# Fewer routing operations on VectorE, and a norm moved to a later place in the step

### Which function is being tuned?

```python
h = tok(x)                                    # embedding, causal conv of 2 taps, relu: (32, 256, 128)
h = h + attn(layernorm(h))                    # 8 heads of 16, relative position bias, softmax
h = h + ffn(layernorm(h))

def ffn(hidden, gate_weight, w1, w2):         # 16 experts, F = 512
    gate_logits = x @ gate_weight.T
    top_vals, top_idx = jax.lax.top_k(gate_logits, 2)
    routing_w = softmax(top_vals)
    mask = any(top_idx == arange(E))
    h = silu(einsum('td,efd->tef', x, w1))
    h_sum = einsum('tef,te->ef', h, mask)     # summed over all tokens of an expert
    h_mean = h_sum / maximum(counts, 1)
    y_mean = einsum('ef,edf->ed', h_mean, w2)
    return einsum('tk,tkd->td', routing_w, y_mean[top_idx])
```

### Which lines change?

- The logits are no longer copied from PSUM: `max` and `max_index` read them there.
- The two comparisons with the expert numbers become one, written as bf16 straight into `chosen_all`, which GpSimd filled by a copy before.
- The gap of the two largest logits is computed by GpSimd in place of VectorE.
- The region's start is added by TensorE, with two more matmuls of ones with `region_parts` in the group that sums the ranks (four matmuls of 32 columns in place of four of 16); VectorE's addition goes.
- The reduction to slots writes int32 itself; the cast goes.
- The first norm `xn` (n+4) moves from behind the score of head 5 half 0 to between the halves of head 7. The second norm `xn2` (n-2) moves behind the score of head 1 half 0 and the slots.

```diff
-        def route_logits(v, b):
+        def route_largest(v, b):
             if b.live:
                 v.wait_ge(S["logit_mm"], b.n + 1)
-                v.tensor_copy(logits[:, :, :].rearrange("p t e -> p (t e)"), logit_ps).then_inc(S["route_dve"], 1)
-        def route_largest(v, b):
-            if b.live:
-                v.wait_ge(S["route_dve"], ROUTE * b.n + 1)
+                wait(v, S["gap_done"], b.n)
                 settled(v, S["vector_passed"], b)
                 for t in range(NT):
                     v.max(largest[:, t, :], logits[:, t, :]).then_inc(S["route_dve"], 1)
@@ -339,25 +335,34 @@
         def route_index(v, b):
             if b.live:
-                v.wait_ge(S["route_dve"], ROUTE * b.n + 1 + NT)
+                v.wait_ge(S["route_dve"], ROUTE * b.n + NT)
                 settled(v, S["vector_passed"], b)
                 for t in range(NT):
                     v.max_index(largest_at[:, t, :], largest[:, t, :], logits[:, t, :]).then_inc(S["route_dve"], 1)
+        def chosen_of(b):
+            return chosen_all[:, :, bass.ds(NT * b.n, NT), :]
         def route_choice(v, b):
+            if b.live:
+                v.wait_ge(S["route_dve"], ROUTE * b.n + 2 * NT)
+                wide = [P, TOP_K, NT, E]
+                at = largest_at[:, :, 0:TOP_K].rearrange("p t k -> p k t").unsqueeze(3).broadcast_to(wide)
+                ex = expert_f[:, :].unsqueeze(1).unsqueeze(1).broadcast_to(wide)
+                v.tensor_tensor(chosen_of(b), ex, at, ALU.is_equal).then_inc(S["route_dve"], 1)
+        def route_gap(g, b):
+            if b.live:
+                g.wait_ge(S["route_dve"], ROUTE * b.n + 1 + 2 * NT)
+                settled(g, S["pool_passed"], b)
+                g.tensor_tensor(gap_all[:, bass.ds(NT * b.n, NT)].unsqueeze(2), largest[:, :, 1:2],
+                                largest[:, :, 0:1], ALU.subtract).then_inc(S["gap_done"], 1)
+        def route_mask(v, b):
             if b.live:
                 v.wait_ge(S["route_dve"], ROUTE * b.n + 1 + 2 * NT)
-                for k in range(TOP_K):
-                    at = largest_at[:, :, k:k + 1].broadcast_to([P, NT, E])
-                    ex = expert_f[:, :].unsqueeze(1).broadcast_to([P, NT, E])
-                    v.tensor_tensor(chosen[b.par][:, k, :, :], ex, at, ALU.is_equal).then_inc(S["route_dve"], 1)
-                v.tensor_tensor(gap_all[:, bass.ds(NT * b.n, NT)].unsqueeze(2), largest[:, :, 1:2],
-                                largest[:, :, 0:1], ALU.subtract).then_inc(S["gap_done"], 1)
-        def route_mask(v, b):
-            if b.live:
-                v.wait_ge(S["route_dve"], ROUTE * b.n + 1 + 2 * NT + TOP_K)
-                v.tensor_tensor(mask[b.par][:, :, :], chosen[b.par][:, 0, :, :], chosen[b.par][:, 1, :, :],
+                v.tensor_tensor(mask[b.par][:, :, :], chosen_of(b)[:, 0, :, :], chosen_of(b)[:, 1, :, :],
                                 ALU.add).then_inc(S["route_dve"], 1)
         def route_count(v, b, tile):
@@ -372,29 +377,21 @@
                     v.wait_ge(S["count_dve"], COUNT * b.n + 1)
                     v.tensor_tensor(nxt[:, 0, :], cur[:, 1, :], m[:, 1, :], ALU.add).then_inc(S["count_dve"], 1)
-        def place(v, b, stage):
-            if not b.live:
-                return
-            if stage == 0:
+        def place_slots(v, b):
+            if b.live:
                 v.wait_ge(S["rank_mm"], b.n + 1)
-                v.tensor_tensor(slot[:, :, :], rank_ps.rearrange("p (t e) -> p t e", e=E),
-                                region[:, :].unsqueeze(1).broadcast_to([P, NT, E]), ALU.add).then_inc(
-                    S["slot_dve"], 1)
-            if stage == 1:
+                rank = rank_ps.rearrange("p (t e) -> p t e", e=E).unsqueeze(1).broadcast_to([P, TOP_K, NT, E])
+                v.tensor_tensor(slot_of[:, :, :, :], chosen_of(b), rank, ALU.mult).then_inc(S["slot_dve"], 1)
+        def place_rows(v, b):
+            if b.live:
                 v.wait_ge(S["slot_dve"], SLOT * b.n + 1)
-                v.tensor_tensor(slot_of[:, :, :, :], chosen[b.par][:, :, :, :],
-                                slot[:, :, :].unsqueeze(1).broadcast_to([P, TOP_K, NT, E]), ALU.mult).then_inc(
-                    S["slot_dve"], 1)
-            if stage == 2:
-                v.wait_ge(S["slot_dve"], SLOT * b.n + 2)
-                v.tensor_reduce(slot_f[:, :], slot_of[:, :, :, :].rearrange("p k t e -> p (k t) e"), AX.X,
-                                ALU.add).then_inc(S["slot_dve"], 1)
-            if stage == 3:
-                v.wait_ge(S["slot_dve"], SLOT * b.n + 3)
                 wait(v, scattered[b.par], 16 * TOP_K * NT * b.half)
-                v.tensor_copy(slot_i[b.par][:, :], slot_f[:, :]).then_inc(S["slot_dve"], 1)
+                with nc.allow_low_precision("whole numbers below 2 ** 24"):
+                    v.tensor_reduce(slot_i[b.par][:, :], slot_of[:, :, :, :].rearrange("p k t e -> p (k t) e"), AX.X,
+                                    ALU.add).then_inc(S["slot_dve"], 1)
...
+            for part, unit in enumerate((REGION_HIGH, CAP // P - REGION_HIGH)):
+                for t in range(NT):
+                    tick(g.tensor_scalar(region_parts[:, part, t, :], expert_f[:, :], float(unit), None, ALU.mult))
...
-                b = at(-2)
-                if b.live:
-                    g.wait_ge(S["route_dve"], ROUTE * b.n + ROUTE)
-                    keep = chosen_all[:, :, bass.ds(NT * b.n, NT), :]
-                    settled(g, S["pool_passed"], b)
-                    g.tensor_copy(keep, chosen[b.par][:, :, :, :]).then_inc(S["chosen_kept"], 1)
+                route_gap(g, at(-2))
                 b = at(1)
...
                 score(0, 0)
-                place(v, at(-3), 0)
                 score(0, 1)
-                place(v, at(-3), 1)
+                place_slots(v, at(-3))
+                score(1, 0)
+                place_rows(v, at(-3))
                 b = at(-2)
                 if b.live:
-                    v.wait_ge(S["rstd2_pool"], RSTD2 * b.n + RSTD2)
+                    v.wait_ge(S["rstd2_pool"], RSTD * b.n + RSTD)
                     wait(v, scattered[b.par], 16 * TOP_K * NT * b.half)
                     for t in range(NT):
                         v.tensor_scalar(xn2[b.par][:, t, :], tile_of(b, t), moments2[:, t, 0:1],
                                         rstd2[:, t:t + 1], ALU.subtract, ALU.mult).then_inc(S["xn2_done"], 1)
-                score(1, 0)
-                place(v, at(-3), 2)
                 score(1, 1)
-                place(v, at(-3), 3)
...
-                route_logits(v, at(-2))
                 score(5, 0)
                 route_largest(v, at(-2))
-                if b.live:
-                    v.wait_ge(S["rstd_pool"], 2 * b.n + 2)
-                    for t in range(NT):
-                        v.tensor_scalar(xn[b.par][:, t, :], tile_of(b, t), moments[b.par][:, t, 0:1],
-                                        rstd[b.par][:, t:t + 1], ALU.subtract, ALU.mult).then_inc(S["xn_done"], 1)
                 bias_piece(2)
                 route_index(v, at(-2))
                 score(5, 1)
...
                 score(7, 0)
+                b = at(4)
+                if b.live:
+                    v.wait_ge(S["rstd_pool"], RSTD * b.n + RSTD)
+                    for t in range(NT):
+                        v.tensor_scalar(xn[b.par][:, t, :], tile_of(b, t), moments[b.par][:, t, 0:1],
+                                        rstd[b.par][:, t:t + 1], ALU.subtract, ALU.mult).then_inc(S["xn_done"], 1)
                 score(7, 1)
                 route_count(v, at(-2), 1)
+                b = at(-1)
...
-                    for t in range(NT):
-                        pe.matmul(rank_ps[:, t * E:(t + 1) * E], earlier[:, :], mask[b.par][:, t, :],
-                                  start=True, stop=False)
-                        mm = pe.matmul(rank_ps[:, t * E:(t + 1) * E], onesb[:, :], before[b.par][:, t, :],
-                                       start=False, stop=True)
+                    pe.matmul(rank_ps, earlier[:, :], mask[b.par][:, :, :].rearrange("p t e -> p (t e)"),
+                              start=True, stop=False)
+                    pe.matmul(rank_ps, onesb[:, :], before[b.par][:, :, :].rearrange("p t e -> p (t e)"),
+                              start=False, stop=False)
+                    for part in range(2):
+                        mm = pe.matmul(rank_ps, onesb[:, :], region_parts[:, part, :, :].rearrange(
+                            "p t e -> p (t e)"), start=False, stop=(part == 1))
                     mm.then_inc(S["rank_mm"], 1)
```

More of the change, by code:

```diff
@@ L49 @@
 ZERO_ROW = E * CAP
+REGION_HIGH = CAP // P // 16 * 16
 UNROLL = 8
@@ L64 @@
 CENTERED = H - CENTERED_FROM
-POOL_CONSTANTS, DVE_CONSTANTS = 23, 16
+POOL_CONSTANTS, DVE_CONSTANTS = 27, 16
 IDENT_MADE, GROUPS_MADE = 7, 9
@@ L147, in tower_kernel @@
         region = sb("region", [P, E])
+        region_parts = sb("region_parts", [P, 2, NT, E], BF16)
```

(35 more changed lines are left out.)

### Where does the old version spend its time?

How to read it: one execution, slowest core, us unless ns; L and a number is a source line. 1 busy time by engine, 2 the same in 40 slices (tenths; PEclk the granted TensorE clock), 3 DMA queues, 4 the chain that set the end, 5 groups by cost and what they waited for, 6 DMA issues and landing times.

```text
span 717.1 us, 18308 instructions
## 1 busy us (share of the span) xinstructions
PE 606.2 (85%) x4522; PEld 403.7 (56%) x4523; DVE 526.4 (73%) x2379; ACT 469.8 (66%) x1107; POOL 296.0 (41%) x508
## 2 busy tenths in 40 slices
PE   3879988888887888888778888899629999999947
PEld 2647766565675666667556666666414444444423
DVE  4367887877886886887688887888485777777775
ACT  1338877766775866677676777678816777777700
POOL 4222355554554545455455555555647730000000
PEclk9989999999998999999999999999958999999979
DMA  2443343232433233233223333231036642222108
GB/s 56 144 110 87 77 104 100 77 95 66 100 95 84 79 83 94 74 94 98 72 76 92 92 92 84 66 82 45 30 102 167 164 113 67 68 67 69 33 1 234
DMA packets 109138, 63.37 MB, mean 88 GB/s; under 512 B 14326, under 2 KB 105987, under 8 KB 109083
## 3 DMA queue, kind: packets, MB, share of 16 engines
q1 hardware_dynamic: 100594, 49.61, 27.0%
q0 software_dynamic: 6176, 12.66, 6.0%
q10 hardware_dynamic: 2313, 0.53, 0.4%
HBM read 23.87 MB, written 13.71 MB: 52 GB/s over the span
## 4 chain that ended last, share of the span: by engine, by line
PE 47%; DVE 21%; issue 15%; POOL 10%; DMA 2%; ACT 2%; DVEq 1%; ACTq 1%; SPq 0%; POOLq 0%
PE ps_score L598 9%; PE ps_turn L598 9%; POOL expert_rows L749 5%; DVE scored L975 5%; PE ps_turn L1153 5%; PE ps_score L1139 5%; PE ps_val L1176 4%; PE bank_b L1245 4%; POOL rstd L760 3%; PE bank_a L1201 2%; DVE xn L1043 2%; DVE largest_at L345 1%; DVE row_max L975 1%; DMA bias_t<-in_L_attn_rel_pos_bias 1%; DVE o_norm L1059 1%
## 5 line engine op out<-in xcount | busy, mean ns | idle before, releaser
L975 DVE CUSTOM_DVE_ANT_0 scored<-ps_score,arena 128x256 f32<-128x256 f32 x512 | 202.8, 414 | 39.2 <-PE ps_score L1139 21.0
L832 ACT ACTIVATE probs<-ps_turn 128x512 f32<-128x512 f32 x256 | 152.5, 601 | 94.7 <-PE ps_turn L1153 76.1
L749 POOL DMA_INDIRECT expert_rows<-xn,slot_i x128 | 127.6, 997 | 100.6 <-DVE slot_i L397 69.6
L1153 PE MATMUL ps_turn<-ident,scored 128*128 128x128 f32 x1024 | 157.8, 277 | 0.7 <-ACT probs L832 0.6
L1139 PE MATMUL ps_score<-arena 96*128 96x256 bf16 x512 | 101.3, 280 | 46.4 <-DVE row_max L975 40.7
L533 DVE TENSOR_TENSOR scored<-scored,probs 128x512 f32 x144 | 99.7, 692 | 44.8 <-ACT probs L450 44.6
L1153 PEld LDWEIGHTS ps_turn<-ident,scored 128*128 128x128 f32 x1024 | 121.1, 143 | 7.9 <-ACT probs L832 1.4
L824 ACT ACTIVATE scored<-scored,minus_max 128x256 f32<-128x256 f32 x256 | 115.4, 504 | 0.0
L1139 PEld LDWEIGHTS ps_score<-arena 96*128 96x128 bf16 x512 | 38.5, 99 | 80.2 <-DVE row_max L975 58.6
L598 PE MATMUL ps_score<-w1T,probs 128*128 x144 | 73.8, 608 | 0.2 <-issue 0.2
L598 PE MATMUL ps_turn<-w1T,probs 128*128 x144 | 72.6, 600 | 0.0
(11 more groups left out here) (219 smaller groups left out, 996.3 us busy)
## 6 DMA issues: line engine op xcount, KB each, us to landing
arena<-qk_part SPq DMA_DIRECT2D x384, 64.0 KB
probs<-expert_rows SPq DMA_DIRECT2D x72, 64.0 KB, 1.8
xnT<-expert_rows SPq DMA_DIRECT2D x72, 64.0 KB, 1.8
tok<-in_x SPq DMA_DIRECT2D x32, 128.0 KB
w_in<-in_L_ffn_w SPq DMA_DIRECT2D x32, 128.0 KB, 3.5
arena<-in_L_ffn_w POOLq DMA_DIRECT2D x64, 64.0 KB, 2.2
out<-hres SPq DMA_DIRECT2D x16, 256.0 KB, 2.7
expert_rows<-xn,slot_i POOLq DMA_INDIRECT x128
```

Source lines behind the costliest of these rows:

```text
L749: g.indirect_dma_start(expert_rows[0:ZERO_ROW, :], bass.IndirectOffsetOnAxis(slot_i[b.par][:, c:c + 1], 0), xn2[b.par][:, t, :], None).the ...
L832: act.activation(probs[:, h, :], ps_turn[h % 2][:, :], ACT.Exp).then_inc(S["exp_done"], 1)
L975: v.tensor_tensor_reduce(scored[:, b.par, h, t * T:(t + 1) * T], ps_score[h % 2][:, t * T:(t + 1) * T], bias[:, h, u:u + T], 1.0, LOW, ALU ...
L1153: mm = pe.matmul(bank[:, j * T + t * P:j * T + (t + 1) * P], scored[:, b.par, h, t * T + j * P:t * T + (j + 1) * P], ident[:, :], start=(j ...
```

### What were the times without the change?

| | before |
|---|---|
| time, median of 3 runs | 717.76 us (717.23 to 718.12) |
| profiled execution | span 717.1 us from first to last instruction; no device time of its own is given beside the runs' 717.23 to 718.12 |
| busy, share of the span | PE 85%, DVE 73%, ACT 66%, POOL 41% |
| mean granted TensorE clock | 0.960 |

### Faster or slower?

Faster: a run takes 1.3% less time than it did.

| | before | changed |
|---|---|---|
| time, median | 717.93 us | 708.74 us (707.03 to 709.56) |
| ratio | | 0.9872 (0.986 to 0.9884) |
| span of the profiled execution | 717.1 us | 707.9 us |
| mean granted TensorE clock | 0.960 | 0.954 |

Faster by 9.2 us, or 1.3%, where 33 us were forecast and 705 us was the upper end of the range.

The account below looks back on a forecast made before the run. TensorE, busy 12.97 of 15.0 us a step, was taken as held by its 1.35 us wait for VectorE's row maxima; less 0.25 us, 1.1 us over some 30 steps gives 33 us: 685 us, range 671 to 705.

Parts of the forecast that it names:

- 1.1 us won in each of 30 steps: Attention loop: TensorE's 1.35 us wait a step less 0.25 us given back, over some 30 full steps, 33 us.
- all steps as plain ones: Attention loop: window of 26 steps in 390 us read as 15.0 us a step, gain applied to some 30 full steps.
- the first norm's wait: VectorE at the first norm waits for rstd behind GpSimd's four scatters, 30.4 us, 1.17 a step; the move removes it.
- its whole wait ahead of the scores: TensorE ahead of the score matmuls waits for VectorE's row maxima, 35.0 us or 1.35 a step; at most this is won.
- a longer wait for the second norm: Second norm, now behind another score and the slots: TensorE's wait, 3.7 us in all, grows by 0.25 us a step.
- The 1.9 us a step that VectorE was to save: VectorE in each loop step: the rstd wait of 1.17 us goes, and near 0.75 us of operations.
- fewer operations: VectorE's routing: logits copy, slots cast, one addition and one of two comparisons go, near 0.75 us a step.
- the comparison that the trace showed at 0.336 us: VectorE's routing: one of two comparisons of 0.336 us goes, the other grows to perhaps 0.45 us.

### Why was the prediction wrong?

The forecast was 685 us (671 to 705), from 1.1 us won in each of 30 steps, 33 us in all; measured were 708.74 us, 9.2 less than before. The direction and the main cause of the gain are the ones named. The sum failed in two steps: it took all steps as plain ones and had no term for the jump of VectorE's loop, whose four long steps lost 16 us; and a plain step won 0.8 us where 1.1 were taken, which makes up most of the other 8 us that are missing.

**Right: the first norm's wait was what held TensorE, and moving the norm ends it.** VectorE stood 30.4 us (in a stretch of 390 us, 26 steps) ahead of this norm for rstd, which GpSimd computes behind its scatters; after the change it stands there no more, and TensorE's wait ahead of the scores fell from 35.0 to 14.1 us. With this norm moved alone, and every routing operation as before, the kernel took 696.25 us against 717.74: 21.5 us, more than twice what the whole change won. That is the main cause of the faster time.

**Wrong: what a plain step wins.** The forecast gave TensorE its whole wait ahead of the scores, 1.35 us a step, less 0.25 us for a longer wait for the second norm. That second wait fell instead (3.7 to 0.4 us in 26 steps). But of the wait ahead of the scores 14.1 us stayed, so 0.8 us a step was won. The 1.9 us a step that VectorE was to save for that came in part from fewer operations, taken as about 0.75 us. No gain from them shows: beyond the moved norm, the rest of the change cost 12.5 us (696.25 to 708.74), 7.5 of them by the place of the loop (below); the other 5 are not clear of the scatter of the runs. A part of the 0.75 us was no cost of an operation: the comparison that the trace showed at 0.336 us takes 0.187 when nothing else holds it up. And a part was lost again: the one slots operation that TensorE waits for, before it may write into the bank of the ranks, now stands behind the second half of head 0's score in place of the first, and TensorE waits 0.20 us there in a plain step, where with the norm moved alone it does not wait. That fits the plain step of 13.91 us against 13.66, but no run moved the slots alone, so what the fewer operations are worth by themselves stays open.

**Wrong: the sum took all steps as plain ones.** In four of them VectorE's loop jumps back, and VectorE stands still for more than 3 us at its head. The waits of the kernel before had that in a line (13.2 us, four times, "on issue"); the prediction passed over it. Before, these four steps were 12.4 us longer than plain ones, and after, 28.5. Of the 16 us more, 8.5 go when the loop is put back to its old place (28.5 to 20.0 us). Some of the rest was hidden before: at two of the four jumps the norm's usual wait of about 1.45 us for rstd was absent behind the gap, some 2.9 us in all. What makes up the remainder no run shows. With VectorE's jumps taken out of both kernels they took 705.49 and 673.72 us, 31.8 us apart, nearly the 33 of the forecast; but that is not the jumps alone, since without the loop a plain step of the changed kernel also fell by 0.33 us, and one of the kernel before by 0.10.

**Of what the long steps lost, 7.5 us is a matter of place alone.** The change removed eight VectorE instructions ahead of the loop. After that VectorE stood still a second time, 1.8 to 2.0 us, behind the first score of each turn. Eight idle memsets in the set-up put the loop's head back where it was: the second gap went, and the changed kernel took 701.2 us. The trace shows three loads of instructions across each jump with the gap, two without it, and the second of the three starts 1.9 us ahead of the score that ends the gap. That makes the second gap a wait for one more load; which engine a load is for the trace does not say. The Trainium skill (Runtime: NRT & Kernel Launch, "Instruction fetch mechanics") says that a taken branch to code outside the loaded blocks has to wait for a fetch; by that rule the trace agrees, with 3.16 us ahead of the first instruction of a turn and a load of instructions within them. It also calls crossing a block's border mostly hidden; right behind a jump it is not, if the second gap is that, and here the measured 1.8 to 2.0 us decides. The size of a block no run here shows.

**Not forecast: VectorE held up by GpSimd.** GpSimd has a subtraction of 1.16 us in every step. In the kernel before it already held up VectorE's comparison in most steps, and the forecast took that time for the comparison's own. With the norm moved, VectorE's addition for the counts falls into it and takes 0.93 us, to its end, where it takes 0.16 alone. With the subtraction later, the norm took the blow (2 x 0.730 us for 2 x 0.336) and the time was 706.58 us, the same but for 2 us. With the subtraction cut to two columns a side, neither was stretched, plain steps fell from 13.91 to 13.13 us and the kernel took 686.09 us. So this stand-still costs the changed kernel up to 22.7 us; of what the runs took away, only the jumps (35.0 us) cost more. It is not what the change lost against the norm alone, since the addition is stretched there as well (0.773 us in the mean). The Trainium skill (SBUF — State Buffer, "Who interferes with whom") says that a VectorE instruction with two inputs in SBUF contends with a GpSimd instruction that reads SBUF, and the later one waits for the other's end; the trace agrees, with the addition's 0.93 us ending as the subtraction does.

### What carries over to other kernels?

A gain read from a plain step holds for plain steps: list the length of every step first, and price the long ones by themselves (here the four jumps of the loop, 12.4 us before and 28.5 after). When instructions are added or removed ahead of a loop, look at the first instructions of each turn for new gaps "on issue" and at the loads of instructions around them, and try the loop at another place in the program, which here was worth 7.5 us. When an engine's operations move in time, check what they now overlap with on an engine that can hold them up, and time the parts of a change alone: here the moved norm alone was worth 21.5 us, and the rest of the change cost 12.5, of which 7.5 was the loop's place in the program.

### What did the hardware show that was not expected?

- A loop's jump back held VectorE for 3.1 to 3.6 us at each of four jumps, and for another 1.8 to 2.0 us a few instructions later when the loop's head lay eight instructions earlier in the program. Three loads of instructions stand across each jump then, and two otherwise.
- A VectorE addition of 16 columns took 0.93 us beside a GpSimd subtraction and 0.16 us without; a norm of 128 columns took 0.730 us against 0.336.
- TensorE's clock falls at the jump. The windows of the changed kernel around one jump show it (the stretch and its length, the busy time of PE, PEld, DVE, ACT and POOL with their instructions, the granted clock, the DMA share and GB/s). The granted clock is at 2.4 GHz, shown as 1.00, ahead of the jump. Over the 6.7 us with the two gaps, in which TensorE worked 1.60 us, it is 0.79 in the mean, with the fall at about 160 us, after TensorE had stood still since 157.3. For the 4.0 us behind them, in which TensorE works all through, it is 0.50, which is 1.2 GHz. That is likely a part of what the long steps cost; no run shows how much:

```profile
151.80:156.30 4.50, 3.74 (x41) 2.39 (x42) 4.25 (x21) 2.71 (x6) 1.99 (x4) 1.00 0.18 51
156.30:163.00 6.70, 1.60 (x19) 1.09 (x17) 1.67 (x10) 0.84 (x2) 1.19 (x3) 0.79 0.40 102
163.00:167.00 4.00, 4.00 (x17) 2.71 (x19) 1.87 (x9) 2.32 (x7) 2.70 (x3) 0.50 0.36 99
167.00:172.70 5.70, 5.70 (x57) 4.72 (x49) 4.21 (x24) 4.98 (x13) 2.21 (x4) 1.00 0.07 23
```

Without VectorE's jumps the granted clock is 1.00 over a whole such step:

```profile
151.00:165.00 14.00, 12.73 (x128) 9.72 (x124) 12.10 (x62) 10.79 (x27) 8.05 (x13) 1.00 0.36 94
```
